# Routed experts around a state-space layer on one core: a reordered head, and the marks of the chosen experts written contiguously

### Which function is being tuned?

```
def ffn(inputs, gate_w, w1, w2):          # E = 8 experts, F = 512, CAP = 160
    tokens = inputs.reshape(-1, D)
    probs = softmax(tokens @ gate_w)
    expert_idx = argmax(probs)
    mask1 = one_hot(expert_idx, E)
    pos = cumsum(mask1, axis=0) - 1        # place of a token in its expert's queue
    sec_mask = mask1[:, :, None] * one_hot(pos, CAP)     # beyond CAP: dropped
    expert_input = einsum('tec,td->ecd', sec_mask, tokens)
    h = relu(einsum('ecd,edf->ecf', expert_input, w1))
    expert_output = einsum('ecf,efd->ecd', h, w2)
    return einsum('tec,ecd->td', probs[:, :, None] * sec_mask, expert_output)

def attn(u, a_params, B_w, C_w, D):       # h -> W h + B u, W orthogonal circulant
    Bu = einsum('bsd,nd->bsn', u, B_w)     # W by eigenvalues lambda(a_params)
    step: h = ifft(lambda * fft(h)).real + bu_t
    return einsum('sbn,dn->bsd', hs, C_w) + D * u

x = x + 0.5 * ffn(layernorm(x), gate_w, w1, w2)
x = x + attn(layernorm(x), a_params, B_w, C_w, D)
x = x + 0.5 * ffn(layernorm(x), gate_w, w1, w2)
```

### What was edited?

- In `choose` the marks are written in the order of the tile, (expert, column), contiguously; `key` is read through a turned view, and `top_key` is repeated over the experts. All four calls are changed.
- `gate_turned(0)` stands before `omega()`; six warm-ups instead of two follow the gate's matmul, and two more stand before each `turn_logits`.
- ScalarE's queue issues `cf` ahead of `par` and `sines`.
- `eigenvalues()` moves from before `mark(0, 0)` to between the ratings of the two groups, where one level of `powers(ct, st)` stood; its second half becomes `group_turn()`, which stands after `mark(0, 0)`. The levels of `powers` move back: 0 and 1 beside `place`, 2 and 3 after `lagged_inputs`, 4 behind the first expert stage.
- Five w1 matmuls instead of four stand before `place`, and the other three, instead of two, before the slots; none is left inside them. The banks alternate throughout, and the waits are adapted.
- The warm-ups in the pause are 26 and 5 instead of 13 and 14; those before the last expert stage 14 instead of 20.

```diff
--- before.py
+++ after.py
@@ -44,9 +44,9 @@
     ROUTE_FROM = PIECES[1][0][1]
     RATED = [(0, 1), (1, 3), (3, 5), (5, NB)]
     RANKS = [2, 6]
-    AHEAD = 4
+    AHEAD = 5
     ROW_BANK = [[2, 3] * 5, [3, 3, 3, 3, 2, 3, 2, 3, 2, 3]]
-    W1_BANK = [0, 1, 0, 1, 0, 1, 3, 3]
+    W1_BANK = [0, 1] * (E // 2)
     SKIP = 2.0 * T
     EPS = 1e-5
 
@@ -263,17 +263,17 @@
 
 
         pe_steps = [
-            steps("i0 c6 i1 c7 u0 i2 d0 i3 u1 i4 l0 l1 u2 i5 d1 i6 i7 l2 l3 l4 l5 u3 i8 d2 i9 l6 l7 l8 l9 "
+            steps("i0 i1 u0 i2 d0 i3 u1 i4 l0 l1 u2 i5 d1 i6 i7 l2 l3 l4 l5 u3 i8 d2 i9 l6 l7 l8 l9 "
                   "u4 o0 o1 d3 u5 o2 o3 d4 o4 u6 o5 d5 u7 o6 d6 o7 d7 o8 o9"),
             steps("i0 x1 i1 x2 u0 i2 d0 i3 u1 i4 l0 l1 l2 l3 l4 u2 i5 d1 i6 i7 o0 u3 i8 d2 i9 o1 l5 l6 l7 l8 l9 "
                   "u4 o2 d3 u5 o3 d4 o4 u6 o5 d5 u7 o6 d6 o7 d7 o8 o9")]
         dve_steps = [
             steps("s0 i0 s1 i1 s2 i2 s3 i3 s4 i4 d0 s5 i5 s6 i6 s7 i7 i8 d1 i9 d2 l0 f0 o0 o1 d3 "
-                  "o2 o3 d4 o4 o5 d5 o6 d6 o7 d7 o8 o9 p5 p6"),
+                  "o2 o3 d4 o4 o5 d5 o6 d6 o7 d7 o8 o9 p4 p5 p6"),
             steps("i0 i1 i2 i3 i4 d0 l0 i5 f0 i6 d1 o0 i7 i8 i9 d2 o1 r1 o2 l1 d3 f1 "
                   "o3 d4 o4 o5 d5 o6 d6 o7 d7 o8 o9")]
         act_steps = [
-            steps("i0 c6 i1 c7 u0 i2 i3 u1 i4 u2 i5 i6 i7 u3 i8 i9 g0 e0 u4 u5 u6 u7"),
+            steps("i0 i1 u0 i2 i3 u1 i4 u2 i5 i6 i7 u3 i8 i9 g0 e0 u4 u5 u6 u7"),
             steps("i0 i1 u0 i2 i3 u1 i4 g0 u2 e0 i5 i6 i7 u3 i8 i9 u4 e1 u5 u6 u7")]
 
         block = ctx.enter_context(nc.Block())
@@ -367,9 +367,9 @@
         @block.scalar
         def _(act):
             act.dma_start(gate[:, :], gate_w).then_inc(d_gate, 16)
+            act.dma_start(cf[:, :], const_first).then_inc(d_first, 16)
             act.dma_start(par[:, :], a_params.rearrange("(n o) -> n o", o=1)).then_inc(d_par, 16)
             act.dma_start(sines[:, :], const_sines).then_inc(d_sines, 16)
-            act.dma_start(cf[:, :], const_first).then_inc(d_first, 16)
             act.dma_start(dsk[:, :], d_skip.rearrange("(n o) -> n o", o=1)).then_inc(d_dsk, 16)
             act.wait_ge(eps_set, 1)
             nc.scalar.activation(table_load[:, 0:1], eps[:, 0:1], ACT.Sqrt)
@@ -392,7 +392,7 @@
             nc.scalar.copy(xj[:, 0, :], bank[6][:, 0:D]).then_inc(x0_sb, 1)
             act.wait_ge(gh_ps, 1)
             nc.scalar.copy(gg[:, :, :], bank[4][:, 0:2 * PITCH].rearrange("p (k c) -> p k c", k=2)).then_inc(gg_sb, 1)
-            for e in range(AHEAD, E - 2):
+            for e in range(AHEAD, E):
                 copy_w1(e)
 
             def slots(n):
@@ -413,9 +413,6 @@
                 for kind, i in act_steps[n]:
                     if kind == "i":
                         slot_in(i)
-                    elif kind == "c":
-                        if n == 0:
-                            copy_w1(i)
                     elif kind == "g":
                         js = slice(*RATINGS[n][i])
                         act.wait_ge(rated, n * NS + RATINGS[n][i][1])
@@ -513,6 +510,8 @@
 
             def eigenvalues():
 
+                V.memset(ct[:, 0:1], 1.0)
+                V.memset(st[:, 0:1], 0.0)
                 dve.wait_ge(omega_ps, 1)
                 link(V.tensor_copy(om[:, 0:1], bank[5][:, E:E + 1]))
                 link(V.tensor_tensor(om[:, 1:2], om[:, 0:1], om[:, 0:1], ALU.mult))
@@ -521,8 +520,9 @@
                 link(V.tensor_scalar(om[:, 2:3], om[:, 1:2], -1.0, 1.0, ALU.mult, ALU.add))
                 V.tensor_tensor(c1[:, 1:2], om[:, 2:3], om[:, 3:4], ALU.mult)
                 link(V.scalar_tensor_tensor(s1[:, 1:2], om[:, 0:1], -2.0, om[:, 3:4], ALU.mult, ALU.mult))
-                V.memset(ct[:, 0:1], 1.0)
-                V.memset(st[:, 0:1], 0.0)
+
+            def group_turn():
+
                 powers(c1, s1, 0, 2)
                 V.tensor_copy(ct[:, 1:2], c1[:, TB:TB + 1])
                 V.tensor_copy(st[0:P // 2, 1:2], s1[0:P // 2, TB:TB + 1])
@@ -577,8 +577,9 @@
                 link(V.tensor_tensor(key[:, ts, :], is_top[:, ts, :],
                                      rev_bf[:, :].unsqueeze(1).broadcast_to([P, wd, E]), ALU.mult))
                 link(V.reduce_max(top_key[:, ts], key[:, ts, :], axis=AX))
-                return V.tensor_tensor(chosen[n][k][:, :, t0 - first:t0 - first + wd].rearrange("p e t -> p t e"),
-                                       key[:, ts, :], top_key[:, ts].unsqueeze(2).broadcast_to([P, wd, E]), ALU.is_equal)
+                return V.tensor_tensor(chosen[n][k][:, :, t0 - first:t0 - first + wd],
+                                       key[:, ts, :].rearrange("p t e -> p e t"),
+                                       top_key[:, ts].unsqueeze(1).broadcast_to([P, E, wd]), ALU.is_equal)
 
             def mark(n, k, parts=(True, True)):
 
@@ -593,7 +594,7 @@
                         link(ins)
                         ins = choose(n, k, g0 * TB, nb * TB)
                         if g == 0:
-                            powers(ct, st, 0, 1)
+                            eigenvalues()
                     link(ins)
                 else:
                     wd = (b1 - b0) * TB
@@ -751,15 +752,14 @@
 
             V.memset(c1[:, 0:1], 1.0)
             V.memset(s1[:, 0:1], 0.0)
-            eigenvalues()
             dve.wait_ge(rev_set, 1)
             mark(0, 0)
-            powers(ct, st, 1, 2)
+            group_turn()
             make_hot(0, 0)
-            powers(ct, st, 2, 3)
+            powers(ct, st, 0, 2)
             index(0)
             lagged_inputs()
-            powers(ct, st, 3, 5)
+            powers(ct, st, 2, 4)
             slots(0)
             outward_tables()
 
@@ -863,7 +863,7 @@
             pe.wait_ge(d_center, 16)
             pe.wait_ge(d_gate, 16)
             M(bank[5][:, 0:E], center[:, :], gate[:, :], start=True, stop=True).then_inc(gate_ps, 1)
-            keep_warm(2)
+            keep_warm(6)
             pe.wait_ge(gate_sb, 1)
 
             def omega():
@@ -895,9 +895,7 @@
                 for e in range(e0, e1):
                     if e % 2 == 0:
                         pe.wait_ge(d_w1[e // 2], 16)
-                    if e == E - 1:
-                        pe.wait_ge(w1c_sb, e)
-                    elif e >= 2:
+                    if e >= 2:
                         pe.wait_ge(w1c_sb, e - 1)
                     M(bank[W1_BANK[e]][:, :], center[:, :], w1s[:, e, :], start=True, stop=True).then_inc(w1c_ps, 1)
 
@@ -936,15 +934,12 @@
                     if kind == "x":
                         if n == 1:
                             keep_warm(i)
-                    elif kind == "c":
-                        if n == 0:
-                            center_w1(i, i + 1)
                     elif kind == "i":
                         pe.wait_ge(d_gather[i], 16 * (n + 1))
                         if i >= 2:
                             pe.wait_ge(slotT_sb, n * NS + i - 1)
                         elif n == 0:
-                            pe.wait_ge(w1c_sb, E - 3 + i)
+                            pe.wait_ge(w1c_sb, E - 1 + i)
                         nc.tensor.transpose(bank[i % 2][:, 0:P], xg[:, i, :], ident)\
                             .then_inc(slotT_ps, 1)
                     elif kind == "l":
@@ -978,8 +973,6 @@
                     else:
                         pe.wait_ge(eo_sb, n * E + min(E, experts_before(i)))
                         mine = [j for j in range(i) if ROW_BANK[n][j] == ROW_BANK[n][i]]
-                        if i == 1 and n == 0:
-                            pe.wait_ge(w1c_sb, E)
                         if mine:
                             pe.wait_ge(row_sb, n * NS + mine[-1] + 1)
                         elif ROW_BANK[n][i] == 2:
@@ -987,10 +980,12 @@
                         nc.tensor.transpose(bank[ROW_BANK[n][i]][:, 0:P], eoT[:, i * P:(i + 1) * P], ident)\
                             .then_inc(row_ps, 1)
 
+            gate_turned(0)
             omega()
-            gate_turned(0)
+            keep_warm(2)
             turn_logits(0)
             gate_turned(1)
+            keep_warm(2)
             turn_logits(1)
             center_w1(0, 2)
             pe.wait_ge(pool_set, 1)
@@ -1008,7 +1003,7 @@
             pe.wait_ge(d_cwT, 16)
             M(bank[4][:, 0:PITCH], basis_out, cwT[:, :], start=True, stop=True)
             M(bank[4][:, PITCH:2 * PITCH], basis_turned, cwT[:, :], start=True, stop=True).then_inc(gh_ps, 1)
-            center_w1(AHEAD, E - 2)
+            center_w1(AHEAD, E)
             pe.wait_ge(xj_r, 1)
             pe.wait_ge(gg_sb, 1)
             slots(0)
@@ -1071,12 +1066,12 @@
                 ins = M(bank[4 + 2 * (k // 2)][:, at_:at_ + PITCH], xj[:, k, :], gg[:, 0, :], start=True, stop=True)
             ins.then_inc(k_ps, 1)
             pe.wait_ge(row_sb, NS)
-            keep_warm(13, 0)
+            keep_warm(26, 0)
             pe.wait_ge(vt_sb, 1)
             pe.wait_ge(out_table, 1)
```

(4 more changed lines are left out.)

### What did one profiled run look like?

How to read it: one execution, slowest core, us unless ns; L and a number is a source line. 1 busy time by engine, 2 the same in 40 slices (tenths; PEclk the granted TensorE clock), 3 DMA queues, 4 the chain that set the end, 5 groups by cost and what they waited for, 6 DMA issues and landing times.

```text
span 153.7 us, 2466 instructions
## 1 busy us (share of the span) xinstructions
PE 125.0 (81%) x762; PEld 96.5 (63%) x762; DVE 98.5 (64%) x420; ACT 53.7 (35%) x139; POOL 44.6 (29%) x62
## 2 busy tenths in 40 slices
PE   5477978478999988467999999999459989999810
PEld 2132328148998975135988889988324489999700
DVE  1076777999977858623577768999993243884220
ACT  0313441435556225036666554410100139443200
POOL 3017000577501777200000000000002777345560
PEclk9999999999999999999999999999965999999995
DMA  4989999646630111296001111101110122011100
GB/s 96 335 314 405 357 316 375 228 152 229 192 139 2 51 53 41 61 304 231 0 1 68 68 68 73 70 0 68 68 68 4 50 52 50 18 34 41 53 34 17
DMA packets 13246, 18.39 MB, mean 120 GB/s; under 512 B 1905, under 2 KB 6833, under 8 KB 13233
## 3 DMA queue, kind: packets, MB, share of 16 engines
q1 hardware_dynamic: 11360, 15.50, 29.0%
q0 software_dynamic: 1280, 2.63, 6.2%
q10 hardware_dynamic: 592, 0.11, 0.4%
HBM read 12.68 MB, written 5.55 MB: 119 GB/s over the span
## 4 chain that ended last, share of the span: by engine, by line
PE 55%; DVE 21%; DMA 9%; issue 6%; ACT 5%; POOLq 1%; POOL 1%; ACTq 1%; DVEq 0%; SPq 0%
PE pair L975 11%; PE pair L964 10%; PE pair L859 6%; DMA sines<-const_sines 4%; PE pair L902 4%; PE pair L879 2%; PE pair L1032 2%; PE pair L929 2%; PE pair L953 2%; DVE x L818 2%; DMA xg<-x,tok 2%; PE pair L987 2%; PE pair L1061 2%; DMA x<-x_scratch 2%; PE pair L1023 2%
## 5 line engine op out<-in xcount | busy, mean ns | idle before, releaser
L348 POOL DMA_INDIRECT xg<-out,tok x10 | 10.0, 1003 | 58.6 <-DVE tok L668 55.8
L859 PE MATMUL pair<-warm_in,ones_bf 128*128 128x512 bf16 x62 | 18.4, 451 | 5.3 <-DMA x<-x_scratch 3.4
L975 PE MATMUL pair<-hT,w2s 128*128 128x160 f32 x128 | 20.3, 301 | 0.9 <-ACT hT L409 0.9
L964 PE MATMUL pair<-xcT,w1s 128*128 128x160 f32 x128 | 20.5, 303 | 0.0
L975 PEld LDWEIGHTS pair<-hT,w2s 128*128 128x128 f32 x128 | 17.8, 190 | 1.4 <-issue 0.7
L964 PEld LDWEIGHTS pair<-xcT,w1s 128*128 128x128 f32 x128 | 18.0, 190 | 0.9 <-issue 0.5
L409 ACT ACTIVATE hT<-pair 128x320 f32<-128x320 f32 x32 | 13.7, 436 | 13.7 <-PE pair L964 12.1
L859 PEld LDWEIGHTS pair<-warm_in,ones_bf 128*128 128x128 bf16 x62 | 6.5, 112 | 13.5 <-issue 7.2
L348 POOL DMA_INDIRECT xg<-x,tok x10 | 10.2, 1018 | 15.5 <-DVE tok L668 12.8
L357 POOL DMA_INDIRECT x_scratch<-xnew,tok x10 | 9.9, 986 | 11.6 <-DVE xnew L749 9.7
L457 ACT ACTIVATE u<-x,snb,srs 128x128 f32<-128x128 f32 x30 | 12.4, 484 | 1.2 <-DVE snb L771 1.2
(11 more groups left out here) (179 smaller groups left out, 228.9 us busy)
## 6 DMA issues: line engine op xcount, KB each, us to landing
x<-x_spaced SPq DMA_DIRECT2D x8, 260.0 KB, 5.8
x_scratch<-x SPq DMA_DIRECT2D x8, 260.0 KB, 2.4
x<-x_scratch SPq DMA_DIRECT2D x8, 260.0 KB, 4.9
xt<-x_turned SPq DMA_DIRECT2D x4, 512.0 KB, 6.3
w1s<-w SPq DMA_DIRECT2D x4, 512.0 KB, 10.0
w2s<-w SPq DMA_DIRECT2D x8, 256.0 KB, 5.6
...
```

Source lines behind the costliest of these rows:

```text
L348: pool.indirect_dma_start(xg[:, j, :], None, (x_rows, out_rows)[n], bass.IndirectOffsetOnAxis(ap=tok[:, j:j + 1], axis=0), bounds_check=T ...
L859: M(bank[to][:, :], ones_bf[:, :], warm_in[:, :], start=True, stop=True)
L964: ins = M(bank[4 + half][:, c * CAP:(c + 1) * CAP], w1s[:, i, ch * P:(ch + 1) * P], xcT[:, i * CAP:(i + 1) * CAP], start=True, stop=True)
L975: ins = M(bank[6 + i % 2][:, 0:CAP], w2s[:, i, c, :], hT[:, i % 2, c, :], start=(c == 0), stop=(c == FC - 1))
```

### What were the times without the change?

| | |
|---|---|
| median of 3 runs | 156.66 us (156.38 to 158.01) |
| profiled execution | 155.46 us, of which 153.7 us span |
| busy, share of the span | TensorE 81%, VectorE 64%, ScalarE 35%, GpSimd 29% |
| mean granted TensorE clock | 0.966 |

### Did it help?

| | before | after |
|---|---|---|
| median of 10 runs each, same chip | 157.46 us (156.38 to 163.18) | 152.73 us (151.79 to 153.07) |
| profiled execution: time, span | 155.46 us, 153.7 us | 152.09 us, 150.3 us |
| granted TensorE clock, mean | 0.966 | 0.927 |

A forecast was written before the change was run, and what follows sets the result against it. One serial pass of five stretches, each bounded by what ends last there. Head 1.4, first expert stage 0.4, pause 0.5 and second routing 0.5 sum to 2.8 us: 152.7 profiled, 153.9 median, range 152.4 to 156.2.

The forecast's parts named there:

- the second routing: Behind the state-space loop: the new `chosen` saves 0.34 for piece 1 and 0.17 for piece 0, together 0.5 us.
- the marks' operation: `chosen` in `choose`: contiguous write and strided read take 0.37 instead of 0.711 us, 0.34 saved for each of four.
- The head: Start to `own_count`: earlier logits and cheaper marks, less the part of `group_turn` that shows; `own_count` at 18.5, gain 1.4 us.
- the rival of the gathers: First gather lands late among the loads of x and `slot_in` waits; priced at 0.8 us lost, 154.7; chance 0.10.
- The pause: Before the state-space loop: `copy_uT(0)` starts at 69.65 instead of 70.15, held by `deviation(1)`; gain 0.5 us.
- The first expert stage: VectorE's queue moves up as it is; a late copy ahead of ScalarE's root goes; gain 0.4 us.
- TensorE isn't late there: First expert stage: work ahead of it frees TensorE by about a microsecond, which gains nothing as TensorE is ahead of VectorE.
- free by cover: Head and first expert stage: moved `powers` levels and last two w1 matmuls are hidden; levels 0 and 1 cost nothing to 0.2.
- The step to the median: Whole kernel: median lies 1.20 us above the profiled execution, before as after; 152.7 profiled gives 153.9.
- The stride: Rival on `chosen`: the strided read costs what the write cost, 0.71 stays; 155.0 us, chance 0.12.
- the cold head: Rival on the head: TensorE stays at the low rate, the head gains 0; 155.3 us, chance 0.15.
- the slower clock of the last stage: Rival on the last experts: with 14 warm-ups the clock isn't up, experts run at half rate; up to 157.9, chance 0.08.

The follow-up runs named there:

- b_head: All of the change but the marks, the pause and the last warm-ups, on the kernel before: 156.2 us against 157.49, ratio 0.9894.
- better: Kernel after with `powers` levels moved into waits and behind the experts, three ratings ahead of the first `slot_in`, 3 and 12 warm-ups: 153.75 us, ratio to before 0.9738.
- b_pause: Only the pause's warm-ups, 26 and 5 instead of 13 and 14, on the kernel before: 156.37 us against 158.79, ratio 0.9895.
- b_again: The kernel before, unchanged, profiled a second time: 158.94 us, span 157.1.
- b_chosen: Only the contiguous write of the marks in `choose`, on the kernel before: 157.94 us against 158.79, ratio 1.0061.
- b_warm: Kernel before with 26 and 5 warm-ups in the pause and ten more ahead of `slots(0)`: 155.47 us against 157.07, ratio 0.9916.
- a_c67: Kernel after with the last two w1 matmuls back among the slots and `AHEAD` 4: 153.83 us, ratio to before 0.9844.
- a_warm: Kernel after with nine more warm-ups ahead of `place(0, 0)`: 153.75 us, ratio to before 0.9799.

### Why was the prediction right, and which of its steps missed?

**The forecast's mechanisms.** Of its four terms the second routing came out as forecast (0.50); the marks' operation was sized at 0.37 and took 0.383. The Trainium skill (Advanced Engine Details and Errata, SBUF Cachelines) has it that an access that meets a different line with each element pays a penalty; the traces agree, with 0.09 over `is_top` for the new read and 0.42 for the old write. That the price would only move from the write to the read, as the prediction drew from it, didn't come. The root starts 0.03 behind the last `slot_in`, as forecast.

**The head: 1.20 for 1.4, by two misses that nearly cancel.** The first logits were 0.9 earlier than forecast, since the sines landed at 8.7, not when `cf` used to (9.6). The forecast that the second logits would not be waited for failed: VectorE was through with `eigenvalues` at 13.12 and waited 0.71 for the last load of `xt`, whose landing time of up to 8.0 us stood in the earlier trace rows; I had followed the second load alone. `group_turn` cost what was worked out (1.83 from the scan's end to `own_count` instead of 1.34). That made 1.95 at `own_count`, 0.5 more than the sum had. Then the rival of the gathers took 0.75: the wait at `xj_part` and the landing, which would have held the first `slot_in` without that wait too. That the sum came near 1.20 is in part luck. Six profiles of the changed head show the same: `own_count` lies anywhere from 17.80 to 18.36, and the first `slot_in` between 30.41 and 30.70. But b_head, whose head is the changed one with the old marks, has 31.77, and better, with a rearranged one, 32.06. Before's own head moves as well: in its five profiles with the head's order untouched (the first five rows of the table of experiments) `own_count` lies between 18.60 and 19.96 and the first `slot_in` between 30.48 and 31.63. b_pause, whose head is before's to the letter, is 0.05 behind after. So the 1.20 is the difference of two executions, and the runs don't settle how much of it the edit gives, if anything; the 1.1% of b_head can as well come from the stage behind it.

**The pause: 1.17 for 0.5; this term was mis-sized.** My bound was `deviation(1)` at 69.28. It stood there because the third tile of x1, which `deviation(1)` waits for, came late in that one execution: `deviation(1)` started 2.9 behind `deviation(0)`, the most in the fourteen profiles. In b_again it was 2.1, in after 1.6. Behind an earlier landing nothing held the first `copy_uT` but the warm-ups, and these the change removed.

**The first expert stage: 0.61 for 0.4, and "TensorE isn't late there" held for the execution that I read.** Of the 0.61, 0.43 is the root, which stood 0.46 behind the last `slot_in` and now stands 0.03 behind it; the other 0.18 is VectorE's queue, which the forecast took to move as it is. The step "free by cover" for `c6` and `c7` missed that they fill TensorE's wait. Six profiles have the two matmuls among the slots (before, b_again, b_chosen, b_pause, b_warm, a_c67): the clock fell in the experts in all but the one that the prediction read and the one with ten warm-ups in the wait. Of the eight that have them ahead, it fell in the three that had VectorE's order or warm-ups changed besides. What I read as the kernel was near its best case: on the last chip before's three runs at a mean granted clock of 0.965 or more took 154.98 to 155.44, its four at 0.911 or 0.912 156.7 to 157.5, its six lowest (0.874 to 0.894) 160.26 to 162.68. It isn't the mean alone: the fastest of all, 154.69, had 0.932, and after is 3.37 shorter at 0.927 than before at 0.966. Where the fall lies counts too.

**The step to the median.** 1.20 lay between before's profiled execution and its median, and I took the same off for after. After's profile lies 0.64 below its median: 0.56 of the 1.1 by which 153.9 was too high. The other 0.57 is the sum above. So the offset wasn't a constant of measurement: 152.09 over 155.46, two executions without a fall in the experts or the pause, is a gain of 2.2%, and the rest of the 2.8% is that before's ordinary runs lie farther above its best than after's do. In the four later sets of runs before's fastest took 154.69 to 155.22, here 156.38, so part of the 2.8% may be that none of its ten runs here was of its best kind. b_again shows one way in which its runs become longer.

**The rivals.** The stride is ruled out (383 ns). So is the cold head: the first four transposes took 0.63 at 9.48, and 1.10 before, and the logits came at 10.22. So is the slower clock of the last stage: 0.96 from 118 to 120, and the experts run at full rate, though 0.12 is lost there. The gathers, given 0.10, came true in the head. The Trainium skill (TensorE: Matmul & The Clock Gate, What's actually happening) has it that the moment of the clock's rise varies from run to run; the traces agree, since four w1 instructions took 3.62 from 15.64 in before and 1.88 from 14.95 in b_warm, whose head is the same code. They show it of the fall too, which came behind 3.16 idle in b_again and not behind 2.53 in another run of the same code.

**Open.** Which fall sits in which of the unprofiled runs; why a fall at the experts costs 0.5 in a_warm and better and 2 to 4 elsewhere, beyond its shorter stretch; and why the best of a_c67 is 1.2 behind the best of after. What the falls add to the ratio, beside the terms of the table of landmarks, is argued and not shown: the one run that took both away from before, b_warm, put warm-ups in the way.
